# Two attention layers on eight cores: values matmuls of odd heads in groups of four key tiles instead of two

**Profiler page.** One profiled execution on the slowest core, in us unless ns is written; L12 is line 12 of the kernel. 1 busy time (PEld: TensorE's weight loads), 2 busy tenths in 40 slices (PEclk: granted clock), 3 DMA queues, 4 the chain that ended last, 5 costly groups with the idle time before them and its releaser, 6 DMA issues.

```text
span 537.0 us, 6566 instructions; the slowest of 8 cores (533.2 to 537.0 us)
## 1 busy us (share of the span) xinstructions
PE 527.5 (98%) x2325; PEld 329.2 (61%) x2325; DVE 368.3 (69%) x566; ACT 300.4 (56%) x519; POOL 257.9 (48%) x144
## 2 busy tenths in 40 slices
PE   6999999999999999999999899999999999999997
PEld 4478666556655666545788675755565566555466
DVE  4677727776777578858772864487678767874873
ACT  2563759456845775472155746765586558546410
POOL 3620390956197629480061009375908790957000
PEclk9899999999999999999999999999999999999999
DMA  8120010100010100021010001020001000000004
GB/s 225 51 80 0 2 39 11 49 1 20 16 45 5 54 21 0 11 89 41 0 40 0 1 0 39 1 62 0 21 0 60 0 21 2 19 0 21 0 1 156
DMA packets 8960, 16.18 MB, mean 30 GB/s; under 512 B 2144, under 2 KB 5216, under 8 KB 8928
## 3 DMA queue, kind: packets, MB, share of 16 engines
q1 hardware_dynamic: 8784, 15.50, 9.3%
q10 hardware_dynamic: 144, 0.26, 0.1%
HBM read 10.51 MB, written 2.10 MB: 23 GB/s over the span
## 4 chain that ended last, share of the span: by engine, by line
PE 95%; DVE 1%; DMA 1%; ACT 1%; issue 0%; POOL 0%; SPq 0%; POOLq 0%
PE bank L983 30%; PE bank L1170 22%; PE bank L1155 13%; PE bank L1052 12%; PE bank L1160 11%; PE bank L1014 3%; PE bank L1058 2%; DMA x_res<-x 1%; PE bank L1070 1%; DVE q_lm L748 0%; PE bank L1078 0%; PE bank L1064 0%; DVE stats L772 0%; ACT q_hh L623 0%; ACT k_h L623 0%; ACT k_lh L633 0%
## 5 line engine op out<-in xcount | busy, mean ns | idle before, releaser
L756 DVE TENSOR_REDUCE mx<-bank 128x1 f32<-128x512 f32 x256 | 163.7, 683 | 59.3 <-PE bank L1052 55.6
L692 ACT ACTIVATE probs<-bank 128x512 f32<-128x512 f32 x256 | 143.4, 598 | 88.3 <-PE bank L1160 81.9
L565 POOL TENSOR_TENSOR sum_pool<-sum_pool,probs 128x1024 f32<-128x1024 f32 x68 | 162.7, 2393 | 7.3 <-ACT probs L692 2.5
L1170 PE MATMUL bank<-probs,v_sb 128*64 128x512 f32 x512 | 124.4, 605 | 0.0
L565 POOL TENSOR_TENSOR sum_pool<-sum_dve,probs 128x1024 f32<-128x1024 f32 x14 | 33.2, 2371 | 178.7 <-ACT probs L692 165.6
L1155 PE MATMUL bank<-q_hh,k_lh 128*128 128x512 f32 x256 | 107.2, 419 | 0.0
L1160 PE MATMUL bank<-q_lm,k_h 65*128 65x512 f32 x256 | 101.6, 397 | 0.0
L1052 PE MATMUL bank<-k_lh,q_hh 128*128 128x512 f32 x256 | 82.4, 406 | 1.9 <-ACT q_hh L631 1.5
L1155 PEld LDWEIGHTS bank<-q_hh,k_lh 128*128 128x128 f32 x256 | 48.3, 189 | 40.7 <-issue 18.7
L1170 PEld LDWEIGHTS bank<-probs,v_sb 128*64 128x64 f32 x512 | 30.9, 136 | 57.7 <-issue 30.2
L1052 PEld LDWEIGHTS bank<-k_lh,q_hh 128*128 128x128 f32 x256 | 46.7, 190 | 25.0 <-DVE mx L756 11.4
(11 more groups left out here) (79 smaller groups left out, 594.9 us busy)
## 6 DMA issues: line engine op xcount, KB each, us to landing
w_stage<-weights SPq DMA_DIRECT2D x15, 512.0 KB, 3.5
recips<-dens SPq DMA_DIRECT2D x96, 32.0 KB, 1.8
y<-x_res SPq DMA_DIRECT2D x8, 256.0 KB, 2.2
x_res<-x SPq DMA_DIRECT2D x3, 512.0 KB, 10.4
sum_pool<-weights SPq DMA_DIRECT2D x1, 512.0 KB, 11.9
x_res<-x ACTq DMA_DIRECT2D x1, 256.0 KB, 5.0
x_res<-x SPq DMA_DIRECT2D x1, 256.0 KB, 4.8
par<-params SPq DMA_DIRECT2D x1, 28.0 KB, 7.0
```

Of the source, the lines that this page charges most:

```text
L565: gp.tensor_tensor(sum_pool[:, :], (sum_dve if first else sum_pool)[:, :], probs_of(layer, h, tile)[:, :], ALU.add).then_inc(adds_pool, 1)
L692: sc.activation(probs_of(layer, h, j)[:, half_of(n)], bank[SCORE_BANKS[g % 3]][:, :], ACT.Exp, scale=SCALE).then_inc(exps_done, 1)
L756: v.reduce_max(mx[:, t, n:n + 1], ps[:, :], axis=AX.X).then_inc(dve_drained, 1)
L1170: done = mm(o_ps[h % 2][rows_of(half), :], v_sb[:, j, h * D:(h + 1) * D], probs_of(layer, h, j)[:, half_of(half)], start=(j == 0), stop=(j ...
```

**Starting point.**

| what | before |
|---|---|
| time, median of 3 runs | 537.3 us (536.74 to 538.16) |
| the profiled execution, its own time | 538.69 us |
| its span on the slowest core | 537.0 us (cores: 533.2 to 537.0) |
| TensorE busy | 527.5 us, 98% |
| VectorE busy | 368.3 us, 69% |
| ScalarE busy | 300.4 us, 56% |
| GpSimd busy | 257.9 us, 48% |
| chain that ended last | TensorE 95%, VectorE 1%, DMA 1%, ScalarE 1% |
| granted TensorE clock, by core | 0.994 to 1.000 |

**Task.**

```python
b, c, h, w = 8, 512, 32, 32
x_norm = _group_norm(x, norm_w, norm_b)                  # 32 groups
qkv = jnp.einsum('bchw,oc->bohw', x_norm, qkv_w) + qkv_b[None, :, None, None]
qkv = qkv.reshape(b, 3, 8, 64, 1024)
q, k, v = (qkv[:, 0], qkv[:, 1], qkv[:, 2])
attn = jnp.einsum('bhdi,bhdj->bhij', q * 64 ** -0.5, k)
attn = jax.nn.softmax(attn, axis=-1)
out = jnp.einsum('bhij,bhdj->bhdi', attn, v).reshape(b, c, h, w)
out = jnp.einsum('bchw,oc->bohw', out, proj_w) + proj_b[None, :, None, None]
return x + out
```

**Modification.** In odd heads the values matmuls are taken after steps 3 and 7, four key tiles at a time, instead of after steps 1, 3, 5 and 7, two at a time; even heads stay as they were. There are seven probability buffers instead of five. The split output of the second head pair goes to the first free parts of h_hi and h_lo and is made in head 5 (steps 2 and 4) instead of at the end of head 4; that of the third pair goes to one query tile and one key tile. The tiles that held the outputs of the first two pairs shrink to one pair.

```diff
-PROBS = 5
+PROBS = 7
...
-VALUES_AT = [[], [2, 1]] * (JT // 2)
+VALUES_AT = [[[], [2, 1]] * 4, [[], [], [], [4, 3, 2, 1]] * 2]
...
-O_HIGH_AT = {(2, JT - 1): 0, (4, JT - 1): 1, (LAST, 0): 2}
-O_LOW_AT = {(2, JT - 1): 0, (4, JT - 1): 1, (LAST, 3): 2}
+O_HIGH_AT = {(2, JT - 1): 0, (5, 2): 1, (LAST, 0): 2}
+O_LOW_AT = {(2, JT - 1): 0, (5, 4): 1, (LAST, 3): 2}
...
-        o_hi01 = sb("o_hi01", [P, 2, T], F32R)
-        o_lo01 = sb("o_lo01", [P, 2, T], F32R)
+        o_hi0 = sb("o_hi0", [P, T], F32R)
+        o_lo0 = sb("o_lo0", [P, T], F32R)
...
-            return (o_hi01[:, pair, :], o_lo01[:, pair, :]) if pair < 2 else (h_hi[:, pair, :], h_lo[:, pair, :])
+            if pair == 2:
+                return q_hh[2][:, :], k_lh[2][:, :]
+            return (h_hi[:, 2 + pair // 2, :], h_lo[:, 2 + pair // 2, :]) if pair else (o_hi0[:, :], o_lo0[:, :])
...
-                        for back in VALUES_AT[j]:
+                        for back in VALUES_AT[h % 2][j]:
```

**Estimate beforehand.** The prediction took TensorE to bound the attention stage. It summed 537.3 - 5.4 (switches) + 7 (key projection) + 12 (banks) + 3 (last head, output pair) = 554 us, took 553 as waits may overlap, range 543 to 561.

**Effect.** Slower: a run takes 3.8% more time than it did.

The changed kernel takes 557.9 us (median of 6 runs, 556.56 to 558.64) against 537.0 us before: a ratio of 1.0381, 95% interval [1.0355, 1.0406], 21 us slower. The profiled execution took 558.64 us, its slowest core 556.9 us.

What follows compares the result with a forecast made beforehand.

Steps and rivals of the forecast that it cites:

- The bottleneck and the sign: Attention stage: TensorE bounds it, busy for 98% of the span; the change makes the kernel slower, chance 0.87.
- The way to a faster kernel: Longer groups: banks and VectorE's idle time inside them hide nearly all waits, leaving 533 us; chance of faster 0.09.
- The saving, 5.4 us: Eight odd heads: each loses two groups, so 16 switches between ordinary and values matmuls go, 0.34 us each.
- The wait behind the key projection: Six odd heads, last key projection: TensorE idles about 1.2 us each until VectorE makes the key's low part; 7 us.
- The wait on the banks: Between two groups of four: TensorE has 6.8 us of work, VectorE 9.7; some 2 us idle in six heads, 12 us.
- The last heads and the moved output pair: Last head, bound by exponentials without groups between, and the moved output pair: together they cost 3 us.

**Why the prediction was right.**

**The bottleneck and the sign: right.** The forecast was that TensorE bounds the attention stage, that joining values groups saves switches, and that the groups had been covering drains on other engines. Measured was 557.9 us against 537.0, forecast 553 with a range of 543 to 561. The main cause is that the odd heads lost the values groups of steps 1 and 5, behind which VectorE and ScalarE drained TensorE's banks: TensorE now waits twice in each of six odd heads, by the profile 1.2 and 1.0 us, and such a head takes 39.8 us instead of 37.0. With only the first half of each odd head joined the kernel took 550.3 us, with only the second half 550.5 us; on cores whose clock stayed whole these are 9.8 and 9.9 us above before, and the full change 18.4 us. With the whole change but no joined groups it took 539.2 us. The way to a faster kernel, that the longer groups hide nearly all the waits and 533 us are left, did not come: they hid only the moved output split.

**The saving, 5.4 us: right.** A group of four held TensorE for 3.59 us, two groups of two for 3.74, and the matmuls around one switch lose another 0.2 us; 16 switches went. A last head with only its second half joined has one switch less and no new wait: it took 21.06 us instead of 21.43. The Trainium skill, in "TensorEngine Tiling (Array Packing)", section Key Properties, says that changing the tiling mode drains TensorE. By that, fewer changes of mode should save time at the borders of groups, and the trace agrees: within a group one more key tile costs 0.86 us, at the borders 0.34 us are lost.

**The wait behind the key projection, forecast 7 us: right in kind, too small.** It was forecast at 1.2 us for each of six heads. A head with only its first half joined grew by 1.32 us, with the saved 0.34 already off, so the wait costs 1.66 us, 10 us in all. The idle time forecast was right (1.21 us by the profile), but three of the four matmuls behind the wait start 0.31 to 0.35 us after the one ahead of them, where the pace is 0.23. This term of the sum was mis-sized. The forecast also named only half of the mechanism: the low part of the key, on VectorE. When the maxima that need it were put elsewhere, the kernel still took 553.9 us, and TensorE waited 1.64 us for exponentials instead, because ScalarE spends 2.56 us on the key's high part and its copies before the next exponential. By the trace both drains need the shelter; no run shortened either of them, so that this would give the time back is not shown.

**The wait on the banks, forecast 12 us: right, a little too large.** A head with only its second half joined grew by 1.49 us, with the saved 0.34 already off: 1.8 us, 11 us in all, where 2 us for a head were forecast. VectorE is idle under the long group, then has 9.5 us of maxima and normalization without a pause, against the forecast's 9.7. With maxima over half of the columns, VectorE's time for one falling from 0.68 to 0.42 us, the kernel took 550.4 us and the wait fell from 1.04 to 0.41 us, so it is VectorE's pace that sets it.

**The last heads and the moved output pair, forecast 3 us: about right.** Each last head grew by 0.5 us net of 0.68 us saved, 2.4 us for both. The moved split costs 1.7 us for both layers where the first half of an odd head is in groups of two, but nothing where it is in a group of four, under which it lies: with only the first half joined head 5 grew no more than the others.

**The step that was missing: TensorE's clock.** The terms as measured make -5.4 + 10 + 11 + 2.4 = 18 us. The rest of the 21 us is about 2.7 us that the forecast did not have, neither in its sum nor among its risks: the slowest core now lies 3.8 us above the undisturbed ones, and lay 1.1 us above them before. The forecast owes little to errors that cancel: 3 us too little behind the key projection, 1 us too much on the banks, 0.6 us too much in the last heads, and these 2.7 us missing. It had taken 553 instead of its sum of 554 because waits might overlap; they did not, as the two halves alone cost 1.32 and 1.49 us for a head and the whole 2.79. Behind some of the new waits the granted clock fell to 1.2 GHz: in one stretch TensorE was busy for 1.09 of 2.30 us, and for the next 3.4 us the granted clock was 0.55; such a head takes 1.55 us more. Which cores are hit differs from run to run, and the slowest of eight sets the time. The Trainium skill, "TensorE: Matmul & The Clock Gate", describes such a thing for another kernel in the section "A second HAM failure mode: psum-queue depth-cycling": short idle times between groups of matmuls as banks are cycled make the clock go down and up again. The runs agree in that all 32 core records of the groups of four with maxima spread out show a clock below 1.000, while 38 of 64 with groups of two in the same placement show 1.000; that one given wait causes a given fall isn't shown, as heads with the same waits kept their clock.

**What to carry to other kernels.**

On a saturated engine with a fixed order of work, ask of every block what the other engines finish behind it before moving it: a 1.87 us group cost 0.34 us in switches and covered 1.7 us of drains. After moving one, walk the bank rotation forward to the next wait, and to the one behind that, since taking away the first only lets the engine run into the second. Where the slowest of eight cores is the metric, new micro-waits can cost more than their length: 1.21 us of idle time cost 1.66 us here, and 1.55 us more in a head where the clock fell.

**What the runs showed of the hardware.**

- A wait of 1.0 to 1.2 us on TensorE is sometimes followed by some 3 to 4 us at half clock, and sometimes not, in heads with the same instructions: 41.4 or 39.8 us for a head. Such stretches came where only one of the two waits was left, too: with only one half of the odd heads joined the slowest core of the profiled execution had a clock of 0.990, for either half. The lowered clock made the slowest core some 4 to 5 us slower than an undisturbed one (556.9 and 552.2 us in one execution).
- Halving the columns of a maximum from 512 to 256 takes its mean on VectorE from 684 to 417 ns, not to half.
- A values group of four key tiles has no cost of its own on TensorE: 3.59 us is 0.15 us under twice 1.87.
